# Attention phase of a graph layer on Trainium2: fp32 products of a step side by side, the sums of K as a column beside V and KV, bias products over all 128 rows

## The chip, the core and the metric

The kernel runs on one core of a Trainium2 chip. The metric is the device time of one execution, in microseconds (us). Before the change it is 2248.41 us, the median of 3 runs (2247.18 to 2248.95).

## What is computed

A layer over 2500 tokens of 512 features (padded to 20 tiles of 128): a relational graph layer over 42500 edges, linear attention with 8 heads, and a mixture of 8 experts with the best two of each token. All in fp32. The attention part, which the change touches, is:

```python
xn = layernorm(x)
z = layernorm(xn) * ln_gamma + ln_beta
q, k, v = heads(z @ qkv_w.T + qkv_b)
q, k = elu(q) + 1, elu(k) + 1
kv = einsum('bhnd,bhne->bhde', k, v)
k_sum = sum(k, over tokens)
out = einsum('bhnd,bhde->bhne', q, kv)
normalizer = einsum('bhnd,bhd->bhn', q, k_sum)
y = (out / (normalizer + 1e-8)) @ out_w.T + out_b + xn
x = x + relu(h_self + agg) + y
```

Beside it stand `agg`, the sum over edges of transformed neighbour rows, and, in the expert part, `bet = einsum('nh,ehd->ed', ins, beta_w) / 16`, of which the attention phase does the products.

## The kernel before

The engines run own programs that meet at semaphores. First comes the relation phase: 17 weight matrices times 20 token tiles, stored to two tables in HBM. Large products are made exact enough by splitting each fp32 operand into a high and a low fp32r part: `three` (L748) issues high x high, high x low and low x high for each of 4 chunks of 128, so 12 products of 128x512. ScalarE rounds the high parts, VectorE subtracts to get the low ones.

The attention phase is a software pipeline of 44 steps (`STEPS`), each with 8 slots. `stage(it)` says which tile is at which stage: A (transposes of z; steps 1 to 40, each of the 20 tiles twice, once for K/V and once for Q), B (K and V projections, steps 2 to 21), C (K^T V, steps 3 to 22), Q (steps 22 to 41), U (steps 23 to 42), O and V (steps 24 to 44). Every engine walks the same steps and slots in program order, and does in each slot what belongs to it:

- SyncE loads `zb` (a tile of xn) for the step, weights through `load_w` (two raw buffers; a load waits until VectorE has made the low part of the block two before it), and two tiles of the beta weights in steps 2 to 16 (`load_bw`). QO's four blocks are loaded in steps 19 to 22.
- ScalarE makes the high part of each gathered pair (`hi_pair`, L588), `z_part` (slot 7: normalizes zb into zz), `xm_part` (slot 5), the evictions of K, V, Q.
- VectorE makes for each pair the one-hot selector and the low part (`st_pre`, L1141) and adds the finished product to `acc` (`st_add`, L1148); in slot order it also makes k from exp and relu, the low part of z, the normalized output, and y.
- GpSimd does nothing but gather: two indirect DMAs of 128 rows of 2 KB for each pair, into a ring of 7 pairs, waiting for the pair 7 before it to be multiplied.
- TensorE's order in a step: slot 0, K^T V (C); slot 1, K or Q projection; slot 2, one beta product, then the transposes of z (A); slot 3, V projection or transposes of q (U); slot 4, output projection (V); slot 6, the other beta product; slot 7, transposes of the output (O) and q times KV (U). Beta products run in steps 3 to 18. Gathered pairs come at the end of slots 1, 3, 5, 7 and, in most steps, 0 (`pair_of_step`, 4 or 5 a step, 196 in all), the selectors' and low parts' work on them being placed two slots ahead (`pair_after`).

K^T V accumulates over 20 tiles in PSUM bank 5, and the sums of K, by a product with two columns of ones, in bank 6. Those products, q times KV (L888) and q times the sums (L889), all transposes and the beta products (8 columns of weights) are plain fp32, each but the transposes in two passes. The bias of K, Q and the output is added by one fp32r product over 2 rows, high and low part of the bias against ones (L806).

Of the kernel before, what the change touches and what calls it, by code (L numbers as in the profile page):

```python
# [121 lines left out]
def build(nc, x, src, dst, et, w_all, b_all, gam_col, bet_col, insT, gate, rmod, gamw, betw, out,  # L122
          hh_d, ht_d, xn_d, tab_d):
    with ExitStack() as ctx:
# [73 lines left out]
        g8 = sb("g8", [NX, 2])  # L198
        psb = [ctx.enter_context(nc.psum_tensor(f"ps{i}", [P, D], F32)) for i in range(8)]

        zb, zz, xmf, kt, vt, kE = (xb[:, i, :] for i in range(6, 12))
        kR = xb[:, 34, :]
        onr = xTl[0:2, 15 * D:15 * D + P]
        bh, bl = xTl[0:2, 16 * D:17 * D], xb[0:2, 37, :]
        kvs = xb[:, 36, :].rearrange("p (k c) -> p k c", k=KC)
        ks2 = xb[:, 37, 0:2 * KC].rearrange("p (k c) -> p k c", c=2)
        nrm = xb[:, 37, 16:32]
        yb = xb[:, 38, :]
        qT = xb[:, 39, :]
        on = vt  # L210
        bw = xb[:, 12:16, :]
# [138 lines left out]
        def _(sp):  # L350
# [62 lines left out]
            def step(it, A=None, L=None, B=None, C=None, Q=None, U=None, O=None, V=None, Y=None):  # L413
                if it < 2 * NT:
                    wait(sp, "m_z", it)
                    sp.dma_start(zb, xn_d[it % NT * P:(it % NT + 1) * P, :]).then_inc(S("z_in"), 16)
                if it == 0:
                    for k in range(2):
                        load_w(sp, QV, k)
                    sp.wait_ge(S("h_ev"), NT * NQ)  # L420
                    load_b(sp, WV, 0)
                    for k in range(2, KC):
                        load_w(sp, QV, k)
                    for h in range(HB):
# [154 lines left out]
        def _(act):  # L579
# [65 lines left out]
            def step(it, A=None, L=None, B=None, C=None, Q=None, U=None, O=None, V=None, Y=None):  # L645
# [10 lines left out]
                for s in range(8):  # L656
# [90 lines left out]
        def _(pe):  # L747
# [74 lines left out]
            def step(it, A=None, L=None, B=None, C=None, Q=None, U=None, O=None, V=None, Y=None):  # L822
                for s in range(8):
                    if 3 <= it <= 18 and s in (2, 6):
                        c = 2 * (it - 3) + s // 4
                        e, k = c // KC, c % KC
                        pe.wait_ge(S(f"bw_in{c % 4}"), 16 * (c // 4 + 1))
                        pe.matmul(psb[7][0:NX, :], ibr[:, e, k, :], bw[:, c % 4, :],
                                  start=False, stop=False, skip_group_check=True).then_inc(S("bw_used"), 1)
                    if s == 0 and C is not None:  # L830
                        pe.wait_ge(S("m_k3"), C + 1)
                        pe.wait_ge(S("m_v"), C + 1)
                        for k in range(KC):
# [11 lines left out]
                    if s == 1 and Q is not None:  # L845
# [5 lines left out]
                        proj(psb[2][:], 0, QQ, "m_k", bias=1)  # L851
                    if s == 2 and A is not None:
                        pe.wait_ge(S("m_z"), A + 1)
                        wait(pe, "m_hi", A)
                        for k in range(KC):
                            a = pe.transpose(psb[4][:, k * P:(k + 1) * P], zz[:, k * P:(k + 1) * P], ident[:])  # L856
                        a.then_inc(S("m_tr"), 1)
                    if s == 3 and B is not None:
# [22 lines left out]
                    if s == 7 and U is not None:  # L881
# [14 lines left out]
            pe.wait_ge(S("zeros"), 1)  # L896
            pe.wait_ge(S("st_ad"), SA)
            for b in (5, 6):
                pe.matmul(psb[b][:], qT[:, 0:P], qT, start=True, stop=False, skip_group_check=True)
            pe.matmul(psb[7][0:NX, :], qT[:, 0:NX], qT, start=True, stop=False, skip_group_check=True)  # L900
            pe.wait_ge(S("ib_ok"), 1)
# [95 lines left out]
        def _(dve):  # L997
# [216 lines left out]
            def bias_row(j):  # L1214
                dve.wait_ge(S("b_rows"), 48)
                b = HS[0:2, j, :]
                ch(dve.tensor_copy(bh, b))
                ch(dve.tensor_tensor(bl, b, bh.bitcast(F32), ALU.subtract))
                ch(dve.tensor_scalar(bl, bl, ident[0:2, 1:2], None, ALU.mult))
                dve.scalar_tensor_tensor(HSr[0:2, j, :], bh.bitcast(F32), ident[0:2, 0:1], bl, ALU.mult, ALU.add).then_inc(S("b_row"), 1)  # L1220

            dve.memset(qT, 0.0).then_inc(S("zeros"), 1)
            dve.wait_ge(S("c_in"), 96)
# [12 lines left out]
            dve.wait_ge(S("k_id"), 1)  # L1236
            dve.tensor_copy(onr, ones[0:2, :])
            dve.wait_ge(S("rs2"), 1)
# [6 lines left out]
            def o_n(O):  # L1245
                dve.wait_ge(S("o_pe"), O + 1)
                ch(dve.tensor_scalar(nrm[:, 0:NX], psb[6][:, 0:NX], EPSN, None, ALU.add))
                ch(dve.reciprocal(nrm[:, NX:2 * NX], nrm[:, 0:NX]))
                dve.tensor_tensor(on.rearrange("p (h e) -> p h e", h=NX), psb[5][:].rearrange("p (h e) -> p h e", h=NX),
                                  nrm[:, NX:2 * NX].unsqueeze(2).to_broadcast([P, NX, D // NX]), ALU.mult).then_inc(S("o_n"), 1)  # L1250

# [7 lines left out]
            def kv_end():  # L1259
                dve.wait_ge(S("m_kv"), NT)  # L1260
                dve.wait_ge(S("b_in0"), 16 * 10)
                for k in range(KC):
                    a = dve.tensor_scalar(vt[:, k * P:(k + 1) * P], brd[:, 0, k * P:(k + 1) * P],
                                          psb[6][:, 2 * k:2 * k + 1], None, ALU.mult)
                ch(a)
                for h in range(2):
                    r = slice(64 * h, 64 * h + 64)
                    c = slice(64 * h, 64 * h + 64)
                    dve.tensor_tensor(kvs[r, :, c], psb[5][r, :].rearrange("p (k c) -> p k c", k=KC)[:, :, c],
                                      vt[r, :].rearrange("p (k c) -> p k c", k=KC)[:, :, c], ALU.add)  # L1270
                    a = dve.tensor_copy(ks2[r, :, h:h + 1], psb[6][r, 0:2 * KC].rearrange("p (k c) -> p k c", k=KC)[:, :, 0:1])
                a.then_inc(S("kvs_ok"), 1)

            def step(it, A=None, L=None, B=None, C=None, Q=None, U=None, O=None, V=None, Y=None):
# [46 lines left out]
                if it == 21:  # L1321
                    ch(dve.memset(kvs[:, :, :], 0.0))
                    ch(dve.memset(ks2[:, :, :], 0.0))

# [202 lines left out]
```

## Time and profile before

| | |
|---|---|
| median of 3 runs | 2248.41 us |
| profiled execution | 2247.53 us, its span 2245.8 us |
| mean granted TensorE clock | 0.954 |
| busy over the span | TensorE 93%, VectorE 79%, ScalarE 32%, GpSimd 60% |
| attention phase | from about 1281 to 1916 us of the span |

Times in rows are us from the span's start. A busy TensorE is not TensorE at its peak: its products are pipelined, and what one costs is the distance between starts. "idle before" is how long the engine waited ahead of an instruction, with the instruction that released it. GpSimd's 0.30 "issue" stands ahead of each of its gathers.

### The profile page before, as it was taken

Reading aid. Unit: us, or ns where it says so; the run is one execution under the profiler, and the core shown is the slowest. Engines: PE = TensorE matmul, PEld = TensorE weight load, DVE = VectorE, ACT = ScalarE, POOL = GpSimd, SP = SyncE. Lnnn points to the kernel's source line nnn. Section 1 sums busy time; section 2 is a strip of 40 time slices with the busy share of each in tenths; the row PEclk is TensorE's granted clock in tenths of the full one; section 3 lists DMA queues with packets and bytes.
Section 4 is the critical chain, followed back from the end, with each engine's and each line's share of the span. In section 5 each row is a group of like instructions: output and inputs, shape, how many; then the busy total and the mean of one; then the engine's idle time right before and its main releaser. Section 6 shows DMA issues by size and latency. Waiting matters only on the chain.

```text
span 2245.8 us, 29995 instructions
## 1 busy us (share of the span) xinstructions
PE 2079.1 (93%) x9624; PEld 1604.2 (71%) x9624; DVE 1777.4 (79%) x3576; ACT 727.6 (32%) x1022; POOL 1351.2 (60%) x1198
## 2 busy tenths in 40 slices
PE   6999899999999999999999789999899999559985
PEld 4878777777778888888888556666677777447861
DVE  5698988998888888887888778777889997784447
ACT  3200000000013333333333356656666665431110
POOL 1007777777627777777777677777777772002325
PEclk9999999999999999999999899999999999669995
DMA  5523322222137777778777867666667764334547
GB/s 206 181 104 124 106 91 91 86 90 77 50 95 230 243 247 245 222 250 241 245 230 242 225 206 234 210 212 199 208 188 214 215 206 103 140 124 151 163 147 244
DMA packets 175663, 397.79 MB, mean 177 GB/s; under 512 B 35710, under 2 KB 36094, under 8 KB 175508
## 3 DMA queue, kind: packets, MB, share of 16 engines
q0 software_dynamic: 77216, 218.64, 34.5%
q1 hardware_dynamic: 98292, 177.22, 22.3%
q8 instruction: 80, 1.31, 0.2%
q14 instruction: 75, 0.61, 0.1%
HBM read 283.21 MB, written 112.53 MB: 176 GB/s over the span
## 4 chain that ended last, share of the span: by engine, by line
PE 81%; DVE 13%; issue 2%; DMA 2%; ACT 1%; POOL 1%; DVEq 1%; SPq 0%; ACTq 0%; POOLq 0%
PE ps L750 18%; PE ps L752 18%; PE ps L751 17%; PE ps L780 7%; PE ps L781 7%; PE ps L772 5%; DVE Gr L1146 1%; DVE HS L1137 1%; DVE G L1069 1%; PE ps L806 1%; PE ps L888 1%; PE ps L962 1%; PE ps L835 1%; PE ps L856 1%; DVE G L1070 1%
## 5 line engine op out<-in xcount | busy, mean ns | idle before, releaser
L750 PE MATMUL ps<-Wh,xTh 128*128 128x512 f32 x1600 | 650.3, 406 | 15.7 <-DVE Wl L342 9.8
L752 PE MATMUL ps<-Wh,xTl 128*128 128x512 f32 x1600 | 630.6, 394 | 0.0
L751 PE MATMUL ps<-Wl,xTh 128*128 128x512 f32 x1600 | 629.6, 393 | 0.0
L553 POOL DMA_INDIRECT G<-h_heads,tbl x366 | 460.7, 1259 | 208.2 <-issue 120.4
L528 POOL DMA_INDIRECT table_scratch<-msg x333 | 330.8, 993 | 221.0 <-DVE msg L1076 119.7
L597 ACT ACTIVATE spp<-G 128x1024 fp32r<-128x1024 f32 x232 | 245.3, 1059 | 417.2 <-PE ps L781 213.4
L750 PEld LDWEIGHTS ps<-Wh,xTh 128*128 128x128 f32 x1600 | 303.5, 190 | 93.2 <-DVE Wl L342 10.7
L752 PEld LDWEIGHTS ps<-Wh,xTl 128*128 128x128 f32 x1600 | 303.1, 189 | 66.8
L751 PEld LDWEIGHTS ps<-Wl,xTh 128*128 128x128 f32 x1600 | 303.9, 190 | 60.9
L1137 DVE TENSOR_TENSOR HS<-ps,brd 128x512 f32<-128x512 f32 x320 | 220.3, 688 | 156.0 <-PE ps L752 146.1
L1152 DVE TENSOR_TENSOR acc<-ps,acc 128x512 f32 x372 | 254.4, 684 | 102.6 <-PE ps L781 93.9
L553 POOL DMA_INDIRECT G<-h_tails,tbl x210 | 251.0, 1195 | 76.0 <-issue 58.2
L1146 DVE TENSOR_TENSOR Gr<-G,spp 128x1024 fp32r<-128x1024 f32 x232 | 282.6, 1218 | 11.0 <-ACT spp L597 10.8
L780 PE MATMUL ps<-spp,ohr 128*128 128x512 f32 x548 | 225.3, 411 | 29.6 <-DVE Gr L1146 20.2
L553 POOL DMA_INDIRECT xb<-h_tails,tbl x162 | 197.5, 1219 | 59.0 <-issue 44.8
L338 ACT ACTIVATE Wh<-Wraw 128x512 fp32r<-128x512 f32 x80 | 49.7, 624 | 563.9 <-DMA Wraw<-in_w_all 444.6
L781 PE MATMUL ps<-Gr,ohr 128*128 128x512 f32 x464 | 184.0, 397 | 0.0
L780 PEld LDWEIGHTS ps<-spp,ohr 128*128 128x128 f32 x548 | 103.9, 190 | 69.1 <-DVE Gr L1146 31.6
L566 POOL DMA_INDIRECT HS<-xn_scratch,fts x47 | 45.3, 963 | 153.8 <-PE ps L962 98.3
L772 PE MATMUL ps<-G 128*128 128x372 f16 x666 | 121.1, 322 | 0.0
L1143 DVE TENSOR_TENSOR ohr<-iotaf,tbl 128x256 fp32r<-128x256 f32 x274 | 115.1, 420 | 0.0
L1090 DVE TENSOR_SCALAR G<-G 128x128 f16<-128x128 f16 x333 | 110.2, 331 | 0.0
(284 smaller groups left out, 3124.8 us busy)
## 6 DMA issues: line engine op xcount, KB each, us to landing
h_heads<-HS SPq DMA_DIRECT2D x160, 256.0 KB, 2.0
h_tails<-HS SPq DMA_DIRECT2D x160, 256.0 KB, 3.6
Wraw<-in_w_all SPq DMA_DIRECT2D x84, 256.0 KB, 4.0
xb<-xn_scratch SPq DMA_DIRECT2D x60, 256.0 KB, 3.9
h_heads<-Wraw SPq DMA_DIRECT2D x47, 256.0 KB, 2.0
xb<-in_betw SPq DMA_DIRECT2D x32, 256.0 KB, 3.8
G<-h_heads,tbl POOLq DMA_INDIRECT x366, 4.5
table_scratch<-msg POOLq DMA_INDIRECT x333
```

Of the source, the lines that this page charges most:

```text
L528: pool.indirect_dma_start(out=tab_d, out_offset=bass.IndirectOffsetOnAxis(ap=adr[:, c:c + 1], axis=0), in_=pay[:, c, :], in_offset=None).t ...
L553: pool.indirect_dma_start(out=raw(st)[:, j, :], out_offset=None, in_=hh_d if st < SH else ht_d, in_offset=bass.IndirectOffsetOnAxis(ap=tbl ...
L597: act.activation(high(st), raw(st), ACT.Copy).then_inc(S("st_hi"), 1)
L750: a = pe.matmul(ps, lh(k), rh(k), start=first and k == 0, stop=False)
L751: a = pe.matmul(ps, lh(k), rl(k), start=False, stop=False)
L752: a = pe.matmul(ps, ll(k), rh(k), start=False, stop=k == KC - 1)
L772: a = pe.matmul(psb[5 + j][:, 0:TH], so_p[:, c % SO, j, :], so_t[:, c % SO, :], start=c == 0, stop=c == EC - 1)
L780: pe.matmul(ps, hot(st)[:, j, :], high(st)[:, j, :], start=j == 0, stop=False)
L781: a = pe.matmul(ps, hot(st)[:, j, :], low(st)[:, j, :], start=False, stop=j == 1)
L1137: dve.tensor_tensor(to, psb[i % HB][:], brd[:, q % 2, :], ALU.add).then_inc(S("h_ev"), 1)
L1146: dve.tensor_tensor(low(st), raw(st), high(st).bitcast(F32), ALU.subtract).then_inc(S("st_lo"), 1)
L1152: dve.tensor_tensor(acc[:, bass.ds(col, D)], pair_bank(st)[:], acc[:, bass.ds(col, D)], ALU.add).then_inc(S("st_ad"), 1)
```

## The change

On TensorE, slot 7's pair comes first in its slot instead of last; K^T V, both beta products of the step and the transposes of z come one after the other in slot 0. With q times KV at the end of slot 7, all plain fp32 work of a step but the transposes of q stands in one block. To feed it, ScalarE's `z_part` is moved from slot 7 to slot 2.

V gets two columns of ones behind each chunk of 128 (`vx`), so that one product of 130 columns gives K^T V and the sums of K; KV and the sums are kept in the same way (`kvs` with 130 columns), so that q times both is one product too. Banks 5 and 6 become one tensor of 1024 columns (`ps56`, seen as `pkv`). The second memset and L836, L889 go. The normalizer is read from the columns 128 and 129 of each chunk.

The bias products run over 128 rows: row 0 holds the high part, row 1 the low part, the others are multiplied by zero; the rows are loaded to all partitions and prepared there.

```diff
-        onr = xTl[0:2, 15 * D:15 * D + P]
+        onr = xTl[:, 15 * D:15 * D + P]
-        kvs = xb[:, 36, :].rearrange("p (k c) -> p k c", k=KC)
-        ks2 = xb[:, 37, 0:2 * KC].rearrange("p (k c) -> p k c", c=2)
+        pkv = ps56[:].rearrange("p (k c) -> p k c", k=KC)
+        kvs = xbf[:, 36 * D:36 * D + KC * (P + 2)].rearrange("p (k c) -> p k c", k=KC)
+        vx = xbf[:, 38 * D:38 * D + KC * (P + 2)].rearrange("p (k c) -> p k c", k=KC)
...
-                        sp.dma_start(HS[0:2, j, :], b_all[m:m + 1, :].to_broadcast([2, D])).then_inc(S("b_rows"), 16)
+                        sp.dma_start(HS[:, j, :], b_all[m:m + 1, :].to_broadcast([P, D])).then_inc(S("b_rows"), 16)
...
+                    if s == 2 and it < 2 * NT:
+                        z_part(it)
...
-                        act.activation(vt, psb[3][:], ACT.Copy).then_inc(S("m_v"), 1)
+                        act.activation(vx[:, :, 0:P], psb[3][:].rearrange("p (k c) -> p k c", k=KC), ACT.Copy).then_inc(S("m_v"), 1)
...
-                    if s == 7 and it < 2 * NT:
-                        z_part(it)
...
-                    pe.matmul(ps, onr, HSr[0:2, bias, :], start=True, stop=False)
+                    pe.matmul(ps, onr, HSr[:, bias, :], start=True, stop=False)
...
-                    if 3 <= it <= 18 and s in (2, 6):
-                        c = 2 * (it - 3) + s // 4
-                        e, k = c // KC, c % KC
-                        pe.wait_ge(S(f"bw_in{c % 4}"), 16 * (c // 4 + 1))
-                        pe.matmul(psb[7][0:NX, :], ibr[:, e, k, :], bw[:, c % 4, :],
-                                  start=False, stop=False, skip_group_check=True).then_inc(S("bw_used"), 1)
+                    st = pair_of_step(it, s)
+                    if s == 7 and st is not None:
+                        pair(st)
                     if s == 0 and C is not None:
                         pe.wait_ge(S("m_k3"), C + 1)
                         pe.wait_ge(S("m_v"), C + 1)
                         for k in range(KC):
                             c = slice(k * P, (k + 1) * P)
-                            pe.matmul(psb[5][:, c], kt[:, c], vt[:, c], start=False, stop=False, skip_group_check=True)
-                            a = pe.matmul(psb[6][:, 2 * k:2 * k + 2], kt[:, c], ones[:, 0:2], start=False, stop=False, skip_group_check=True)
+                            a = pe.matmul(pkv[:, k, 0:P + 2], kt[:, c], vx[:, k, :], start=False, stop=False, skip_group_check=True)
                         a.then_inc(S("m_kv"), 1)
+                    if s == 0 and 3 <= it <= 18:
+                        for c in range(2 * (it - 3), 2 * (it - 2)):
+                            e, k = c // KC, c % KC
+                            pe.wait_ge(S(f"bw_in{c % 4}"), 16 * (c // 4 + 1))
+                            pe.matmul(psb[7][0:NX, :], ibr[:, e, k, :], bw[:, c % 4, :],
+                                      start=False, stop=False, skip_group_check=True).then_inc(S("bw_used"), 1)
+                    if s == 0 and A is not None:
+                        pe.wait_ge(S("m_z"), A + 1)
+                        wait(pe, "m_hi", A)
+                        for k in range(KC):
+                            a = pe.transpose(psb[4][:, k * P:(k + 1) * P], zz[:, k * P:(k + 1) * P], ident[:])
+                        a.then_inc(S("m_tr"), 1)
...
-                            pe.matmul(psb[5][:, c], qT[:, c], kvs[:, k, :], start=(k == 0), stop=(k == KC - 1), skip_group_check=True)
-                            a = pe.matmul(psb[6][:, 2 * k:2 * k + 2], qT[:, c], ks2[:, k, :], start=(k == 0), stop=(k == KC - 1), skip_group_check=True)
+                            a = pe.matmul(pkv[:, k, 0:P + 2], qT[:, c], kvs[:, k, :], start=k % 2 == 0, stop=k % 2 == 1, skip_group_check=True)
                         a.then_inc(S("o_pe"), 1)
-                    st = pair_of_step(it, s)
-                    if st is not None:
+                    if s < 7 and st is not None:
                         pair(st)
```

## Rows read from the trace of the kernel before

**Rows 1.** Busy time by stretch, Q stretch: us, engines busy (x instructions), clock, DMA.
```profile
1750.00:1800.00 50.00, 49.66 (x250) 38.61 (x248) 46.66 (x73) 37.13 (x58) 39.86 (x34) 1.00 0.71 212
```

**Rows 2.** GpSimd's instructions by form: xcount, busy, mean ns, idle before; K/V, then Q.
```profile
L553 POOL DMA_INDIRECT G<-h_tails,tbl x112 | 134.0, 1197 | 45.1 <-issue 31.4 <-PE ps L781 13.7
L553 POOL DMA_INDIRECT xb<-h_tails,tbl x82 | 100.5, 1225 | 31.1 <-issue 23.2 <-PE ps L781 8.0
...
L553 POOL DMA_INDIRECT G<-h_tails,tbl x88 | 105.7, 1201 | 27.3 <-issue 24.4 <-PE ps L781 2.9
L553 POOL DMA_INDIRECT xb<-h_tails,tbl x67 | 78.8, 1176 | 21.6 <-issue 18.3 <-PE ps L781 3.3
```

**Rows 3.** TensorE in order of time, a bias product: start, us, what, [idle before].
```profile
1759.49 0.39 PE L781 MATMUL ps<-xTl,ohr 128*128 128x512 f32 x1
1759.81 0.49 PE L806 MATMUL ps<-HSr,xTl 2*128 2x512 f32 x1
1760.23 0.50 PE L750 MATMUL ps<-xTh 128*128 128x512 f32 x1
1760.57 0.39 PE L751 MATMUL ps<-xTl,xTh 128*128 128x512 f32 x1
1760.80 0.39 PE L752 MATMUL ps<-xTh,xTl 128*128 128x512 f32 x1
```

**Rows 4.** All engines in order of time, step 14: K^T V and the pair behind it.
```profile
1488.74 0.38 PE L835 MATMUL ps<-xb 128*128 128x128 f32 x2
...
1488.95 0.28 PE L836 MATMUL ps<-ones,xb 128*128 128x2 f32 x2
...
1489.16 1.21 DVE L1146 TENSOR_TENSOR Gr<-G,xTh 128x1024 fp32r<-128x1024 f32 x1
...
1490.44 0.49 PE L780 MATMUL ps<-xTh,xTl 128*128 128x512 f32 x1
```

**Rows 5.** TensorE in order of time, same step: a beta product and transposes.
```profile
1495.84 1.02 PE L828 MATMUL ps<-xb 128*8 128x512 f32 x2
1496.79 0.66 PE L856 MATMUL ps<-ident,xb 128*128 128x128 f32 x4
1497.20 0.47 PE L750 MATMUL ps<-Wh,xTh 128*128 128x512 f32 x1
```

**Rows 6.** All engines in order of time, same step: ahead of the slot-7 pair.
```profile
1501.28 0.69 DVE L1152 TENSOR_TENSOR acc<-ps,acc 128x512 f32 x1 [3.08 <-PE ps L781]
...
1502.01 1.02 PE L828 MATMUL ps<-xb 128*8 128x512 f32 x2
...
1503.49 0.50 PE L780 MATMUL ps<-xTh,xTl 128*128 128x512 f32 x1 [0.46 <-DVE Gr L1146]
```

**Rows 7.** VectorE, SyncE's queue and ScalarE, each in order of time, step 22.
```profile
1616.40 0.68 DVE L342 TENSOR_TENSOR Wl<-Wraw,Wh 128x512 fp32r<-128x512 f32 x1
...
1617.94 1.22 DVE L1146 TENSOR_TENSOR Gr<-G,xTh 128x1024 fp32r<-128x1024 f32 x1
...
1617.49 0.43 SPq L416 DMA_DIRECT2D xb<-xn_scratch  x1
...
1615.94 0.60 ACT L670 ACTIVATE xb<-ps 128x512 f32<-128x512 f32 x1 [2.32 <-PE ps L752]
...
1622.24 0.81 ACT L620 ACTIVATE xb<-xb,nb,rs 128x512 f32<-128x512 f32 x1 [0.32 <-DMA xb<-xn_scratch]
...
1628.04 0.63 ACT L338 ACTIVATE Wh<-Wraw 128x512 fp32r<-128x512 f32 x1 [4.47 <-DMA Wraw<-in_w_all]
```

**Rows 8.** Engines in order of time near the last pairs: gather, high part, low part.
```profile
1868.58 0.96 POOL L553 DMA_INDIRECT xb<-h_tails,tbl  x1 [0.30 <-issue]
...
1871.31 1.76 POOL L553 DMA_INDIRECT xb<-h_tails,tbl  x1 [0.30 <-issue]
...
1877.52 1.06 ACT L597 ACTIVATE xTh<-xb 128x1024 fp32r<-128x1024 f32 x1 [1.74 <-DMA xb<-h_tails,tbl]
...
1883.64 1.22 DVE L1146 TENSOR_TENSOR xTl<-xb,xTh 128x1024 fp32r<-128x1024 f32 x1
```

More of the change, by code:

```diff
@@ L198, in build @@
         g8 = sb("g8", [NX, 2])
-        psb = [ctx.enter_context(nc.psum_tensor(f"ps{i}", [P, D], F32)) for i in range(8)]
-        zb, zz, xmf, kt, vt, kE = (xb[:, i, :] for i in range(6, 12))
-        kR = xb[:, 34, :]
-        onr = xTl[0:2, 15 * D:15 * D + P]
-        bh, bl = xTl[0:2, 16 * D:17 * D], xb[0:2, 37, :]
-        kvs = xb[:, 36, :].rearrange("p (k c) -> p k c", k=KC)
-        ks2 = xb[:, 37, 0:2 * KC].rearrange("p (k c) -> p k c", c=2)
+        psb = [ctx.enter_context(nc.psum_tensor(f"ps{i}", [P, D], F32))[:] for i in range(5)]
+        ps56 = ctx.enter_context(nc.psum_tensor("ps56", [P, 2 * D], F32))
+        psb += [ps56[:, 0:D], ps56[:, D:2 * D], ctx.enter_context(nc.psum_tensor("ps7", [P, D], F32))[:]]
+        pkv = ps56[:].rearrange("p (k c) -> p k c", k=KC)
+        zb, zz, xmf, kt, on, kE = (xb[:, i, :] for i in range(6, 12))
+        kR = xb[:, 34, :]
+        onr = xTl[:, 15 * D:15 * D + P]
+        bh, bl = xTl[:, 16 * D:17 * D], xb[:, 37, :]
+        xbf = xb[:, :, :].rearrange("p a d -> p (a d)")
+        kvs = xbf[:, 36 * D:36 * D + KC * (P + 2)].rearrange("p (k c) -> p k c", k=KC)
+        vx = xbf[:, 38 * D:38 * D + KC * (P + 2)].rearrange("p (k c) -> p k c", k=KC)
         nrm = xb[:, 37, 16:32]
@@ L209, in build @@
         qT = xb[:, 39, :]
-        on = vt
         bw = xb[:, 12:16, :]
@@ L851, in step @@
                         proj(psb[2][:], 0, QQ, "m_k", bias=1)
[L852 to L857, printed above, removed]
                     if s == 3 and B is not None:
@@ L887, in step @@
                             c = slice(k * P, (k + 1) * P)
-                            pe.matmul(psb[5][:, c], qT[:, c], kvs[:, k, :], start=(k == 0), stop=(k == KC - 1), skip_group_check=True)
-                            a = pe.matmul(psb[6][:, 2 * k:2 * k + 2], qT[:, c], ks2[:, k, :], start=(k == 0), stop=(k == KC - 1), skip_group_check=True)
+                            a = pe.matmul(pkv[:, k, 0:P + 2], qT[:, c], kvs[:, k, :], start=k % 2 == 0, stop=k % 2 == 1, skip_group_check=True)
                         a.then_inc(S("o_pe"), 1)
-                    st = pair_of_step(it, s)
-                    if st is not None:
+                    if s < 7 and st is not None:
                         pair(st)
             pe.wait_ge(S("h_ev"), NT * NQ)
-            pe.wait_ge(S("zeros"), 1)
+            pe.wait_ge(S("zeros"), 2)
             pe.wait_ge(S("st_ad"), SA)
             for b in (5, 6):
-                pe.matmul(psb[b][:], qT[:, 0:P], qT, start=True, stop=False, skip_group_check=True)
-            pe.matmul(psb[7][0:NX, :], qT[:, 0:NX], qT, start=True, stop=False, skip_group_check=True)
+                pe.matmul(psb[b][:], on[:, 0:P], on, start=True, stop=False, skip_group_check=True)
+            pe.matmul(psb[7][0:NX, :], on[:, 0:NX], on, start=True, stop=False, skip_group_check=True)
             pe.wait_ge(S("ib_ok"), 1)
@@ L1215, in bias_row @@
                 dve.wait_ge(S("b_rows"), 48)
-                b = HS[0:2, j, :]
+                b = HS[:, j, :]
                 ch(dve.tensor_copy(bh, b))
                 ch(dve.tensor_tensor(bl, b, bh.bitcast(F32), ALU.subtract))
-                ch(dve.tensor_scalar(bl, bl, ident[0:2, 1:2], None, ALU.mult))
-                dve.scalar_tensor_tensor(HSr[0:2, j, :], bh.bitcast(F32), ident[0:2, 0:1], bl, ALU.mult, ALU.add).then_inc(S("b_row"), 1)
-            dve.memset(qT, 0.0).then_inc(S("zeros"), 1)
+                ch(dve.tensor_scalar(bl, bl, ident[:, 1:2], None, ALU.mult))
+                dve.scalar_tensor_tensor(HSr[:, j, :], bh.bitcast(F32), ident[:, 0:1], bl, ALU.mult, ALU.add).then_inc(S("b_row"), 1)
+            dve.memset(on, 0.0).then_inc(S("zeros"), 1)
+            dve.memset(vx[:, :, P:P + 2], 1.0).then_inc(S("zeros"), 1)
             dve.wait_ge(S("c_in"), 96)
@@ L1236, in _ @@
             dve.wait_ge(S("k_id"), 1)
-            dve.tensor_copy(onr, ones[0:2, :])
+            dve.tensor_copy(onr, ones[:])
             dve.wait_ge(S("rs2"), 1)
@@ L1246, in o_n @@
                 dve.wait_ge(S("o_pe"), O + 1)
-                ch(dve.tensor_scalar(nrm[:, 0:NX], psb[6][:, 0:NX], EPSN, None, ALU.add))
+                ch(dve.tensor_scalar(nrm[:, 0:NX].rearrange("p (k c) -> p k c", k=KC), pkv[:, :, P:P + 2], EPSN, None, ALU.add))
                 ch(dve.reciprocal(nrm[:, NX:2 * NX], nrm[:, 0:NX]))
-                dve.tensor_tensor(on.rearrange("p (h e) -> p h e", h=NX), psb[5][:].rearrange("p (h e) -> p h e", h=NX),
-                                  nrm[:, NX:2 * NX].unsqueeze(2).to_broadcast([P, NX, D // NX]), ALU.mult).then_inc(S("o_n"), 1)
+                dve.tensor_tensor(on.rearrange("p (k h e) -> p k h e", k=KC, h=2),
+                                  pkv[:, :, 0:P].rearrange("p k (h e) -> p k h e", h=2),
+                                  nrm[:, NX:2 * NX].rearrange("p (k h) -> p k h", h=2).unsqueeze(3).to_broadcast([P, KC, 2, D // NX]),
+                                  ALU.mult).then_inc(S("o_n"), 1)
             def y(O):
@@ L1262, in kv_end @@
                 for k in range(KC):
-                    a = dve.tensor_scalar(vt[:, k * P:(k + 1) * P], brd[:, 0, k * P:(k + 1) * P],
-                                          psb[6][:, 2 * k:2 * k + 1], None, ALU.mult)
+                    a = dve.tensor_scalar(on[:, k * P:(k + 1) * P], brd[:, 0, k * P:(k + 1) * P],
+                                          pkv[:, k, P:P + 1], None, ALU.mult)
                 ch(a)
@@ L1268, in kv_end @@
                     c = slice(64 * h, 64 * h + 64)
-                    dve.tensor_tensor(kvs[r, :, c], psb[5][r, :].rearrange("p (k c) -> p k c", k=KC)[:, :, c],
-                                      vt[r, :].rearrange("p (k c) -> p k c", k=KC)[:, :, c], ALU.add)
-                    a = dve.tensor_copy(ks2[r, :, h:h + 1], psb[6][r, 0:2 * KC].rearrange("p (k c) -> p k c", k=KC)[:, :, 0:1])
+                    dve.tensor_tensor(kvs[r, :, c], pkv[r, :, c], on[r, :].rearrange("p (k c) -> p k c", k=KC)[:, :, c], ALU.add)
+                    a = dve.tensor_copy(kvs[r, :, P + h:P + h + 1], pkv[r, :, P:P + 1])
                 a.then_inc(S("kvs_ok"), 1)
@@ L1322, in step @@
                     ch(dve.memset(kvs[:, :, :], 0.0))
-                    ch(dve.memset(ks2[:, :, :], 0.0))
             for st in FIRST:
```

## The prediction

> **What bounds the kernel now.** I read the granted clock first, then the busy time by stretch, then the attention phase (1290 to 1915 us) in order of time, engine by engine, then what GpSimd waits for. The change lies in that phase alone. It is a loop of 44 steps: in steps 2 to 21 TensorE computes K and V of a token tile and adds K^T V (the K/V stretch, about 1303 to 1612); in steps 22 to 43 it computes Q, the attention product and the output product (the Q stretch). Steps 0 to 40 also carry 196 gathered edge pairs: GpSimd fetches two tiles for each, ScalarE makes the high part, VectorE the selector and low part, TensorE multiplies, VectorE adds.
>
> In the Q stretch TensorE is busy 49.7 of 50 us, and VectorE 46.7 [rows 1]. That isn't all: GpSimd's gathers take 1.20 us plus 0.30 us of issue each, and over 1303 to 1612 GpSimd waited for TensorE for 21.7 us in 15 waits, over 1640 to 1873 for 6.2 us in 15 waits [rows 2]. A wait holds the usual 0.30, so the true slack is 21.7 - 4.5 = 17.2 us in the K/V stretch and 1.7 us in the Q stretch. In the Q stretch three engines are full at once, and a faster TensorE meets GpSimd at once.
>
> **Part 1, bias products over 128 rows.** Around a product over 2 rows the starts stand at 1759.49, 1759.81, 1760.23 and 1760.57, 1.08 us for three intervals; plain neighbours start 0.23 apart, as at 1760.57 and 1760.80 (11 such intervals follow) [rows 3]. With 128 rows nothing differs from a plain product: 0.69. Saved: 0.39 each, 60 times. The preparation of the bias (four VectorE operations, three times) keeps its 512 columns, hence its time; its loads grow from 4 KB to 256 KB each, three of them, at about 1272, with TensorE not yet in the phase. I take 0, with 1.5 us of loss as the other bound.
> A rule speaks against this part: the Trainium skill, TensorE: Matmul & The Clock Gate, section LDWEIGHTS, says that a weight load over 32 rows takes as long as one over 128, since columns count. By that the part would save nothing. The Trainium skill, TensorEngine Tiling (Array Packing), section Key Properties, says that a change of tiling mode drains TensorE, and with that the row agrees.
>
> **Part 2, sums of K as a column beside KV.** Eight calls run from 1488.74 to 1490.44, 1.70 us; the two passes of the first 128-column product take 0.21 [rows 4]. Four products of 130 columns, two passes each, should take 4 x 0.225 = 0.90. If only the 0.15 of the 2-column passes went, it would be 1.10. I take 0.90, as both pass and weight load then keep their rate: 0.80 saved a step, at most. The same holds for Q with KV. VectorE's normalizer reads the same number of elements: 0.
>
> **Part 3, fp32 work side by side.** Beta product (M=8): 0.95 to the next start; four transposes: 0.41 to the next start [rows 5]. In the K/V stretch the second beta product of a step, at slot 6, costs nothing today: it starts at 1502.01, and TensorE waits anyway until 1503.49, because VectorE, woken at 1501.28 by the end of the slot-3 pair, must add, select and subtract before the slot-7 pair [rows 6]. Moved to slot 0 it is paid: +0.90. That wait of TensorE stays; its cover is gone. So a step with beta products (16 of them) changes by -0.80 (sums) -0.39 (bias) -0.15 (transposes 0.41 to 0.35, and 0.09 as the product after a change of kind starts some 0.32 behind the last instead of 0.23, as in rows 3) +0.90 = -0.44: **-7.0 us**.
> The 4 K/V steps without them have another limit: the slot-0 pair needs VectorE's low part, which ends at 1489.16 + 1.21 = 1490.37, just where TensorE gets to it (1490.44) [rows 4]. New fp32 block 0.90 + 0.35 = 1.25, short of 1.63: the saving of the sums pays only for the transposes. Left: 0.41 + 0.09 + 0.39 = 0.89, times 4: **-3.6 us**. K/V stretch: **-10.6 us**, within GpSimd's 17.2.
>
> **Part 4, z_part from slot 7 to slot 2 of ScalarE.** In most steps it is free, as ScalarE waits for K or Q right behind it (2.32 us ahead of 1615.94, even in this step) [rows 7]. Not in step 22. SyncE's queue: load_w(QO, 2) of step 21 waits for the low part of QO's first block (VectorE, slot 1 of step 22, 1616.40), and the load of zb for step 22 stands behind it at 1617.49; ScalarE could start on it only at 1622.24, released by the transfer [rows 7]. Today that is slot 7. At slot 2, ScalarE stands still until then; behind it are queued the high part of the slot-5 pair, the evictions of Q, xm_part and three more high parts. VectorE's low part of the slot-5 pair, now at 1617.94, starts at 1622.24 + 0.71 (z) + 1.00 (high part) = 1623.95: 6.0 us late, and with it the low part of QO's second block, the fourth block's load, and ScalarE's wait for that load (ended 1628.04) [rows 7]. TensorE waits; VectorE's chain sets the pace here. **+6.0 us**, bounds +3 and +7. Who also waits: GpSimd, its ring of 7 pairs being full.
>
> **Part 5, the Q stretch.** TensorE could save 0.78 (two bias products), 0.80 (sums) and 0.35 (transposes): 1.9 us of a step. The slot-7 pair, now ahead of the fp32 block, also reaches VectorE earlier. But VectorE is free for only 3.34 of 50 us [rows 1], 0.95 of a step of 14.3; and GpSimd for 1.7 in all. Beyond that TensorE can only eat GpSimd's lead. Near the end a gather that began at 1868.58 let ScalarE start at 1877.52; VectorE used the result at 1883.64, and ScalarE needs 1.06 [rows 8]: 1883.64 - 1.06 - 1877.52 = 5.0 us of lead, 4.4 for its neighbours; I take 4.5. Up to the last pair: 1.7 + 4.5 = **-6.2 us** (bounds 1.7 and 17).
> Behind the last pair only TensorE counts: one step of 1.6, one of 1.2, two bias products more: **-3.3 us**.
>
> **Sum.** -10.6 + 6.0 - 6.2 - 3.3 = -14.1 us. The profiled execution took 2247.53 us (span 2245.8), 0.9 below the median of 2248.41, which is noise here. 2247.5 - 14.1 = **2233 us** (2233.4). This kernel's runs spread over 1.8 us, so 0.2% (4.5 us) is about what can be told from no change.
>
> **Rivals.**
> A. GpSimd doesn't bind: gathers vary from 0.96 to 1.76 us [rows 8] and could keep up. Then VectorE binds: 18 steps x 0.95 = 17.2 in place of 6.2: 2247.5 - 10.6 + 6.0 - 17.2 - 3.3 = 2222. For it: gathers near 0.96 exist; against it: their mean was 1.20 to 1.23 in the K/V and 1.18 to 1.20 in the Q stretch, whatever VectorE's load.
> B. The stall of step 22 is hidden (the load comes early, or TensorE was late in any case): 2227. Against it: the order of SyncE's queue in rows 7.
> C. Rows of the array don't matter (the rule of part 1): 20 bias products in the K/V stretch and 4 at the end lose 0.39 each, 9.4 us: 2242 to 2243. Rows 3 speak against it.
> D. Slower. Gathers grow: VectorE's operations are packed closer, and GpSimd's gathers stretch beside them, up to 1.76. As all 349 gathers of the two stretches then follow each other, each 0.1 us more costs 35 us, against the slack of 17.2 + 1.7 + 4.5 + 3.3 = 26.7. It decides from 0.077 us a gather (1.50 to 1.58 with its issue); at 0.12 it gives 2247.5 + 41.9 - 26.7 = 2263. Against it: the mean is the same within 2% (1.21 and 1.19) in the K/V stretch, where VectorE waits 3 us at a time [rows 6], and in the Q stretch, where it is full [rows 1, 2]. The Trainium skill, SBUF — State Buffer, section Who interferes with whom, says that a VectorE operation with two SBUF inputs contends with GpSimd instructions that read SBUF. That would be the mechanism of D, and nothing in the sum uses it.
> E. Savings meet waits I haven't listed (SyncE, evictions), and the stall costs its upper bound: between 2243 and 2252, no change to be told.
>
> **How the numbers follow.** Forecast, a Q stretch bound by GpSimd, with the stall of step 22: 0.47. A: 0.18. B: 0.10. C: 0.04. D: 0.11. E: 0.10. The time is that of the likeliest. The forecast's own spread is 2226 to 2240 (sums at 1.10 a step: +3; stall at 3 or 7; lead 2 to 7). The range must take in most of A and B and the near part of E: 2217 to 2246. Faster by over 0.2%: the forecast, A, B and most of C, 0.78; within: E and a rest, 0.11; slower: D, 0.11.
>
> **What would show it.** (1) Starts around a bias product 0.23 apart. (2) KV and Q-KV in about 0.9 us. (3) Step distance in the K/V stretch down by 0.44 where beta products run, and TensorE's wait ahead of the slot-7 pair up by about 1 us. (4) In step 22 ScalarE's operation on zb, at slot 2, released by the transfer of zb, and TensorE idle for some 6 us more. (5) In the Q stretch GpSimd never waiting, ScalarE waiting for gathers, step distance about 14.0. If GpSimd still waits there and steps take 13.4, A holds; if gathers average over 1.28 us, D does; if the stall is missing, B. The forecast is wrong, above all, if the mean gather isn't what this trace shows.

## The result and the profile after

The changed kernel took 2224.16 us in the median of 4 runs (2221.97 to 2227.82), the kernel before, run beside it, 2248.68 us. The ratio is 0.9895, with a 95% interval of 0.9881 to 0.9910: 24.5 us less, where 14.1 us were forecast. The profiled execution took 2221.97 us (span 2220.2), 25.6 less than that of before. In the code after, lines 780/781 of the kernel before are 783/784, 806 is 809, 828 is 841, 856 is 847, 1146 is 1149 and 1309 is 1314; 835 is now K^T V with its sums, and 893 Q with KV.

Busy time by stretch, changed kernel. Columns: window, its length, then busy us (x instructions) of TensorE, its weight loads, VectorE, ScalarE and GpSimd, the granted clock, the DMA share, GB/s. The 1750 row answers to [rows 1].
```profile
1400.00:1500.00 100.00, 90.05 (x397) 64.23 (x397) 76.24 (x110) 61.77 (x93) 75.44 (x66) 1.00 0.72 219
...
1600.00:1650.00 50.00, 35.79 (x154) 27.13 (x152) 44.02 (x74) 32.55 (x50) 40.25 (x33) 0.86 0.70 211
...
1750.00:1800.00 50.00, 46.58 (x238) 37.72 (x237) 48.51 (x77) 37.16 (x58) 39.34 (x36) 1.00 0.72 216
```
TensorE has fallen from 49.66 to 46.58 us of 50; VectorE has risen from 46.66 to 48.51. TensorE is no longer the full engine of the Q stretch.

TensorE in order of time, a step of the Q stretch (answers to [rows 3]) and then slot 7 and slot 0 of a K/V step ([rows 4 to 6]).
```profile
1752.99 1.06 PE L893 MATMUL ps<-xb 128*128 128x130 f32 x8
1753.89 0.60 PE L847 MATMUL ps<-ident,xb 128*128 128x128 f32 x4
...
1755.05 0.40 PE L784 MATMUL ps<-Gr,ohr 128*128 128x512 f32 x1
1755.29 0.39 PE L809 MATMUL ps<-HSr,xTl 128*128 128x512 f32 x1
1755.52 0.40 PE L753 MATMUL ps<-xTh 128*128 128x512 f32 x1
...
1477.72 0.50 PE L783 MATMUL ps<-spp,ohr 128*128 128x512 f32 x1 [1.42 <-DVE Gr L1149]
...
1478.76 1.06 PE L835 MATMUL ps<-xb 128*128 128x130 f32 x8
1479.75 1.88 PE L841 MATMUL ps<-xb 128*8 128x512 f32 x4
1481.56 0.66 PE L847 MATMUL ps<-ident,xb 128*128 128x128 f32 x4
```
Starts around the bias product stand 0.24 and 0.23 apart, so the 0.39 is gone. Q with KV begins at 1752.99 and the next block at 1753.89: 0.90. K^T V, with beta products behind it, takes 0.99 (1478.76 to 1479.75). The two beta products fill 1.81 of slot 0, and TensorE's wait ahead of the slot-7 pair is 1.42 instead of 0.46: the cover that moved away.

**A ledger by steps.** Once in each step VectorE makes the low part of z (line 1309 before, 1314 after; 40 times). Its start times in the two traces show where the gain arose. "Gain" is before minus after.

| mark | before | after | gain |
|---|---|---|---|
| #1 | 1301.41 | 1300.55 | 0.9 |
| #4 | 1350.33 | 1344.28 | 6.1 |
| #21 | 1610.05 | 1595.50 | 14.6 |
| #22 | 1626.44 | 1617.44 | 9.0 |
| #24 | 1657.84 | 1643.21 | 14.6 |
| #40 | 1887.45 | 1867.73 | 19.7 |
| end | 2247.53 | 2221.97 | 25.6 |

Three things stand in it: 5.2 us from #1 to #4, where the forecast had some 2; a stall of 5.6 at #22; and 5.6 gained again by #24. From #4 to #16 most beta steps (those with beta products) take 15.29 to 15.35 us against 15.76 to 15.83, and over all twelve the mean is 0.45 less, where 0.44 was forecast.

The stall, changed kernel: ScalarE, VectorE, TensorE and GpSimd, each in order of time (answers to [rows 7]).
```profile
1607.13 0.81 ACT L623 ACTIVATE xb<-xb,nb,rs 128x512 f32<-128x512 f32 x1 [9.73 <-DMA xb<-xn_scratch]
...
1608.92 1.23 DVE L1149 TENSOR_TENSOR Gr<-G,xTh 128x1024 fp32r<-128x1024 f32 x1 [5.53 <-ACT xTh L600]
...
1610.20 0.80 PE L783 MATMUL ps<-xTh,xTl 128*128 128x512 f32 x1 [7.16 <-DVE Gr L1149]
...
1602.93 0.95 POOL L556 DMA_INDIRECT xb<-h_tails,tbl  x1 [0.30 <-issue]
1604.19 0.95 POOL L556 DMA_INDIRECT xb<-h_tails,tbl  x1 [0.30 <-issue]
1605.45 0.96 POOL L556 DMA_INDIRECT xb<-h_tails,tbl  x1 [0.31 <-issue]
1606.71 0.95 POOL L556 DMA_INDIRECT xb<-h_tails,tbl  x1 [0.30 <-issue]
1607.97 0.97 POOL L556 DMA_INDIRECT G<-h_tails,tbl  x1 [0.31 <-issue]
```
ScalarE waited 9.73 us for zb, VectorE 5.53 behind it, TensorE 7.16: the stall as forecast. The last rows are what the forecast had overlooked: GpSimd, which it took to be the next limit, did not stop. It ran five gathers with nothing but its issue time between, and all of them at its shortest duration.

### The profile page after: what moved, and what is told of

Read it like the earlier page. It is cut to its first block, busy times and chain, and to the rows that moved or that the text cites. A ratio compares the mean times of both kernels' runs of the same rounds, so it can differ in the third digit from the quotient of the medians.

```text
span 2220.2 us, 29355 instructions
## 1 busy us (share of the span) xinstructions
PE 2018.4 (91%) x9304; PEld 1571.9 (71%) x9304; DVE 1779.3 (80%) x3576; ACT 731.1 (33%) x1022; POOL 1347.4 (61%) x1198
## 4 chain that ended last, share of the span: by engine, by line
PE 73%; DVE 15%; POOL 3%; issue 3%; DMA 3%; ACT 1%; DVEq 1%; SPq 0%; ACTq 0%; POOLq 0%
PE ps L753 17%; PE ps L755 17%; PE ps L754 17%; PE ps L783 6%; PE ps L784 6%; PE ps L775 5%; DVE Gr L1149 2%; POOL G L556 2%; PE ps L841 1%; DVE HS L1140 1%; DVE G L1072 1%; DVE xTl L1149 1%; POOL xb L556 1%; DVE acc L1155 1%; PE ps L965 1%
## 5 line engine op out<-in xcount | busy, mean ns | idle before, releaser
L753 PE MATMUL ps<-Wh,xTh 128*128 128x512 f32 x1600 | 642.3, 401 | 15.9 <-DVE Wl L345 9.6
L341 ACT ACTIVATE Wh<-Wraw 128x512 fp32r<-128x512 f32 x80 | 49.7, 624 | 562.8 <-DMA Wraw<-in_w_all 462.3
L556 POOL DMA_INDIRECT xb<-h_tails,tbl x162 | 192.5, 1188 | 52.9 <-issue 45.0
L1146 DVE TENSOR_TENSOR ohr<-iotaf,tbl 128x256 fp32r<-128x256 f32 x274 | 115.9, 423 | 0.0
```

What stands on the lines that cost most here:

```text
L556: pool.indirect_dma_start(out=raw(st)[:, j, :], out_offset=None, in_=hh_d if st < SH else ht_d, in_offset=bass.IndirectOffsetOnAxis(ap=tbl ...
L753: a = pe.matmul(ps, lh(k), rh(k), start=first and k == 0, stop=False)
```

## The experiments

Theory at the start: the Q stretch is bound by VectorE rather than by GpSimd alone; the stall of step 22 is given back; a beta product in slot 0 costs 0.90 a step. The rival is the forecast: GpSimd bounds, the stall is paid.

**Part 1 alone (e1_bias).** The kernel before with the rows of the bias products changed, and nothing else:
```diff
-                pe.matmul(ps, onr, HSr[0:2, bias, :], start=True, stop=False)
+                pe.matmul(ps, onr, HSr[:, bias, :], start=True, stop=False)
```


> The kernel before with part 1 alone (bias products over all 128 rows). Theory T (VectorE bounds the Q stretch, GpSimd only keeps pace): 20 K projections shorten by 0.39 us, 7.8 us, and the 40 bias products of the Q stretch give 0.78 a step up to VectorE's free 0.95, some 11 us more: about 2230 us. Rival G (GpSimd bounds the Q stretch, as forecast): 7.8 plus at most 5: about 2236 us. Rival C (rows do not matter): 2248 us and starts around the bias product still 1.08 and 0.69 us.

Measured: 2231.29 us, ratio 0.9917 (0.9904 to 0.9931): 17.6 us less than before, near the theory's 2230. From #1 to #21 it needs 301.3 us against 308.6: 7.3 of the 7.8 that 20 K projections at 0.39 should give. From #26 to #38 its mean step is 14.16 us, against 14.66 before and 14.11 in the changed kernel: parts 2 and 3 add almost nothing there. So most of what the change brings can be had by this part alone.

**Parts 1 and 2, without 3 and 4 (e2_noside).** The changed kernel with the old places:
```diff
-                    if s == 0 and 3 <= it <= 18:
-                        for c in range(2 * (it - 3), 2 * (it - 2)):
+                    if 3 <= it <= 18 and s in (2, 6):
+                        c = 2 * (it - 3) + s // 4
...
-                    if s == 2 and it < 2 * NT:
+                    if s == 7 and it < 2 * NT:
                         z_part(it)
```
(The transposes of z return to slot 2, the slot-7 pair to the end of its slot.)

> The changed kernel with part 3 and part 4 undone: bias over 128 rows and the sums column stay, the beta products are back in slots 2 and 6, the transposes of z in slot 2, ScalarE's z in slot 7. Theory T (the second beta product was hidden in the wait ahead of the slot 7 pair and is paid in slot 0): each of 16 steps shortens by 0.39 + 0.80 = 1.2 instead of 0.43, so the K/V stretch is some 12 us shorter than in the changed kernel unless GpSimd caps it (its free time there was 17 us): 2212 to 2220 us, and no 5.5 us stall in step 22. Rival (side by side is itself the gain): slower than the changed kernel, 2228 to 2235 us.

Measured: 2223.90 us, ratio 0.9890 (0.9875 to 0.9905), the same as the changed kernel. The theory missed: most K/V steps take 15.34 to 15.38 us, as with part 1 alone (15.34 to 15.41). The 0.80 that the block gave up became a new wait. TensorE in order of time, this kernel:
```profile
1481.14 0.50 PE L783 MATMUL ps<-spp,ohr 128*128 128x512 f32 x1 [0.46 <-DVE Gr L1147]
...
1482.18 1.06 PE L838 MATMUL ps<-xb 128*128 128x130 f32 x8
1483.86 0.50 PE L783 MATMUL ps<-xTh,xTl 128*128 128x512 f32 x1 [0.62 <-DVE Gr L1147]
```
The pair behind the KV block needs VectorE's next low part, and a shorter block only reaches that wait sooner. The forecast had seen this limit in the four steps without beta products ("just where TensorE gets to it"). So in the old order the sums column saves nothing in a step whose slot 0 has a gathered pair. In the three that have none, #9, #13 and #18, K^T V is followed by the projection, and the step is 0.9 shorter (15.65 to 15.69 against 16.55 to 16.62). Together, parts 3 and 4 bring no time at the end, but part 3 changes what part 2 is worth, as the next run shows.

**Part 2 alone undone (e8_split).** The changed kernel with the sums as products of their own again:
```diff
-                            a = pe.matmul(pkv[:, k, 0:P + 2], kt[:, c], vx[:, k, :], ...)
+                            pe.matmul(pkv[:, k, 0:P], kt[:, c], vx[:, k, 0:P], ...)
+                            a = pe.matmul(pkv[:, k, P:P + 2], kt[:, c], vx[:, k, P:P + 2], ...)
```
(and the same for Q with KV). It ran beside the changed kernel itself, e9_after.

> The changed kernel with part 2 alone undone: the sums are again products of 2 columns of their own, beside the 128-column ones (KV with K's sums, and Q with both). Taken out of the order of before, the sums bought nothing in the K/V stretch (step distance 15.36 with and 15.37 without). Theory T (in slot 0, with both beta products and no wait behind it, the block is on the path): 0.8 more a step, K/V steps 16.1 to 16.2 us instead of 15.34, and the end some 5 to 12 us later, since the Q stretch makes part of it up: 2229 to 2236 us. Rival (the sums are hidden here too): 2223 to 2226 us with steps of 15.34.

> The changed kernel itself again, to stand beside the two below on one chip: 2224 us give or take 3, ratio near 0.9895.

Measured: 2242.35 us against 2226.23 for the changed kernel (ratios to before 0.9976 and 0.9907). Most K/V beta steps take 16.05 to 16.13 us, 0.78 more. In this order the block of slot 0 lies wholly on the path, as beta products and transposes behind it give VectorE its time. The expected 5 to 12 were too few: none of it was made up later, and 16.1 us stand at the end.
```profile
1487.26 0.38 PE L835 MATMUL ps<-xb 128*128 128x128 f32 x2
1487.48 0.28 PE L836 MATMUL ps<-xb 128*128 128x2 f32 x2
...
1489.03 1.88 PE L842 MATMUL ps<-xb 128*8 128x512 f32 x4
1490.85 0.66 PE L848 MATMUL ps<-ident,xb 128*128 128x128 f32 x4
1491.26 0.48 PE L783 MATMUL ps<-xTh,xTl 128*128 128x512 f32 x1
```
From 1487.26 to 1489.03 are 1.77 us for the eight calls, 0.78 more than the 0.99 above, and the pair at 1491.26 waits for nothing.

**The second beta product back in slot 6 (e4_bw6, and again e10_bw6).**
```diff
-                    if s == 0 and 3 <= it <= 18:
-                        for c in range(2 * (it - 3), 2 * (it - 2)):
+                    if s in (0, 6) and 3 <= it <= 18:
+                        for c in (2 * (it - 3) + s // 6,):
```


> The changed kernel with the second beta product of a step back in slot 6, ahead of the pair that TensorE waits 1.42 us for. Theory T (it costs 0.90 a step in slot 0 and nothing in slot 6): 16 x 0.9 = 14 us if no other engine binds, less where GpSimd does, whose free time left is some 10 us: 2212 to 2218 us, and the step distance in the K/V stretch goes from 15.34 to 14.5 to 15.0 us. Rival (side by side saves the drain that a lone product costs): no change or slower, 2224 to 2230 us.

> The kernel with the second beta product in slot 6 again, beside the changed kernel on the same chip. If its 4.6 us are real: 2219 to 2221 us, 3 to 6 below the changed kernel. If they were chance: within 2 us of it.

Measured: 2219.51 us, ratio 0.9863 (0.9848 to 0.9878); the second time 2221.55, ratio 0.9886, beside 2226.23 for the changed kernel on the same chip. Both times 4.7 us better, though less than the 2212 to 2218 expected: this beats both kernels. The step distance is 14.41 to 14.48 in most steps up to #15, 0.87 less a step, but then 14.4 to 15.7 up to #20. GpSimd's instructions over 1400 to 1600 us, the changed kernel and then this one (count, busy, mean ns, idle before by releaser):
```profile
L556 POOL DMA_INDIRECT G<-h_tails,tbl x73 | 89.1, 1220 | 27.5 <-issue 18.9 <-PE ps L784 8.6
L556 POOL DMA_INDIRECT xb<-h_tails,tbl x55 | 65.3, 1187 | 20.3 <-issue 14.8 <-PE ps L784 5.5
```
```profile
L556 POOL DMA_INDIRECT G<-h_tails,tbl x75 | 89.4, 1192 | 22.9 <-issue 21.6 <-PE ps L784 1.2
L556 POOL DMA_INDIRECT xb<-h_tails,tbl x56 | 72.3, 1291 | 17.1 <-issue 15.8 <-PE ps L784 1.2
```
The gaps that ended with TensorE have shrunk from 14.1 us (18 of them) to 2.4 (8). Each holds the usual 0.30 of issue, so 8.7 us of true waiting have become none. The gathers themselves grew from a mean of 1206 ns to 1234 over both forms, 3.7 us over 131 of them. What is left, 5.0 us, is about what came through: some 14 us were saved on TensorE (16 times 0.87), and GpSimd's stream let 4.7 pass.

**The stall taken away (e3_z22, e7_best).** ScalarE's operation on zb stays in slot 2, but for step 22 goes back to slot 7; e7_best has the beta product in slot 6 as well.
```diff
-                    if s == 2 and it < 2 * NT:
+                    if s == 2 and it < 2 * NT and it != 22:
                         z_part(it)
...
+                    if s == 7 and it == 22:
+                        z_part(it)
```


> The changed kernel with ScalarE's z of step 22 alone back in slot 7, which takes the 5.5 us stall away. Rival as forecast (the stall is paid whole): 5.5 us less, 2218.7 us. Theory T (the stall is given back, since it moves TensorE's slow clock off the Q projection and the rings fill meanwhile: steps 23 and 24 were 5.6 us shorter): within 1.5 us of the changed kernel, 2223 to 2225 us, with step 22 near 16.4 us and steps 23 and 24 near 15.7 us again.

> A candidate: the changed kernel with the second beta product in slot 6 and ScalarE's z of step 22 in slot 7. Theory G (GpSimd's stream, which had no wait left from 1400 us on with the beta product in slot 6, sets the end): the stall's 5.5 us are not won, 2218 to 2221 us. Rival (the stall is on the path once the K/V stretch is shorter): 2214 us.

Measured: 2226.91 us (0.9906, 0.9890 to 0.9921) and 2220.18 us (0.9876, 0.9854 to 0.9898). Neither is faster than its twin with the stall, 2224.16 and 2219.51. In e3_z22, #22 comes 21.94 - 16.38 = 5.6 us sooner behind #21; from #22 to #28 it needs 84.8 us, the changed kernel 80.6, so 4.2 of the 5.6 are lost again by #28 and 5.1 by #40. (The two traces stand at 1698.24 and 1698.07 at #28, as that of e3_z22 was 1.5 us later at #21.) The stall exists, but it is not paid.

**Who bounds the Q stretch (e5_lowhalf, e6_plain, e56_both).** From pair 109 of this phase on (step 23): VectorE lighter, GpSimd lighter, both. e5_lowhalf leaves out the low part of the second tile of each pair, and TensorE multiplies its high part twice; e6_plain fetches 128 fixed rows in place of the second gather. So the sums of these kernels are not those of the layer, and only their times count.
```diff
+                h = slice(0, 1) if st >= SA + 109 else slice(0, 2)
-                dve.tensor_tensor(low(st), raw(st), high(st).bitcast(F32), ALU.subtract).then_inc(S("st_lo"), 1)
+                dve.tensor_tensor(low(st)[:, h], raw(st)[:, h], high(st)[:, h].bitcast(F32), ALU.subtract).then_inc(S("st_lo"), 1)
```
```diff
+                    if j == 1 and st >= SA + 109:
+                        pool.dma_start(out=raw(st)[:, j, :], in_=ht_d[0:P, :]).then_inc(landed, 16)
+                        continue
```


> The changed kernel with VectorE lighter in the Q stretch: in the last 87 pairs the low part is made of the first tile only, and TensorE multiplies the second tile's high part in its place (so TensorE has the same work, and these sums lack the low part of half of the rows). VectorE loses 0.57 us a pair, 2.8 us of a 14.2 us step; the gathers are untouched. Theory V (VectorE alone bounds the Q stretch): the step goes to TensorE's need of some 13.3 us, 0.9 a step over 17 steps, 15 us less: about 2209 us. Theory G (GpSimd's gathers, at 1.43 us each with their issue, bound the run from step 23 on): only what the gathers shorten when VectorE is less busy, 0 to 5 us: 2219 to 2224 us.

> The changed kernel with GpSimd lighter in the Q stretch: in the last 87 pairs the second tile is fetched by a plain DMA of 128 fixed rows in place of the gather (so these sums are of the wrong rows; VectorE, ScalarE and TensorE have the same work, the DMA rings the same bytes). Theory V (VectorE alone bounds): 2223 to 2225 us, no change. Theory G (GpSimd alone bounds): step distance to VectorE's 14.15 or below, with 5 to 10 us less: 2214 to 2219 us. If both are full (VectorE 49.3 of 50 us busy, GpSimd without a wait), each alone gives at most 2 to 4 us: 2220 to 2222 us.

> Both edits together: half of the low parts and the second gather of the last 87 pairs left out as in the two kernels beside it. Where VectorE and GpSimd bound the Q stretch together, this gives far more than the sum of the two alone: the step goes to TensorE's 13.3 us, about 15 us less, 2209 us. Where one of them alone bounds, it gives what that one's kernel gives.

Busy time over 1750 to 1800, one row for each of the three, in that order:
```profile
1750.00:1800.00 50.00, 48.39 (x245) 39.22 (x245) 41.88 (x80) 39.54 (x61) 38.87 (x37) 1.00 0.76 229
```
```profile
1750.00:1800.00 50.00, 47.03 (x241) 38.19 (x240) 49.08 (x79) 36.44 (x54) 30.87 (x34) 1.00 0.67 216
```
```profile
1750.00:1800.00 50.00, 50.00 (x261) 42.11 (x260) 43.54 (x86) 40.34 (x64) 30.05 (x38) 1.00 0.75 240
```

| kernel | us | mean step, #26 to #38 | full engine |
|---|---|---|---|
| before | 2248.7 | 14.66 | TensorE, 49.7 of 50 |
| after | 2224.2 | 14.11 | VectorE 48.5, and GpSimd |
| e6_plain | 2219.9 | 13.68 | VectorE, 49.1 |
| e5_lowhalf | 2208.2 | 13.21 | GpSimd, no gap beyond its issue time |
| e56_both | 2198.8 | 12.79 | TensorE, 50.0 |

With GpSimd relieved, VectorE sets 13.68, which is 0.98 below before; rival A had worked out 0.95. With VectorE relieved, GpSimd sets the pace, yet at a faster one: its gathers became shorter. GpSimd's instructions of the kernel before and of the changed kernel over 1640 to 1850, and of e5_lowhalf over 1640 to 1820:
```profile
L553 POOL DMA_INDIRECT G<-h_tails,tbl x80 | 96.1, 1201 | 24.8 <-issue 22.2 <-PE ps L781 2.6
L553 POOL DMA_INDIRECT xb<-h_tails,tbl x60 | 70.7, 1178 | 19.4 <-issue 16.1 <-PE ps L781 3.3
```
```profile
L556 POOL DMA_INDIRECT G<-h_tails,tbl x82 | 95.3, 1163 | 25.0 <-issue 23.2 <-PE ps L784 1.8
L556 POOL DMA_INDIRECT xb<-h_tails,tbl x63 | 71.8, 1140 | 19.2 <-issue 17.4 <-PE ps L784 1.8
```
```profile
L556 POOL DMA_INDIRECT G<-h_tails,tbl x72 | 77.4, 1074 | 21.9 <-issue 21.0 <-PE ps L785 0.9
L556 POOL DMA_INDIRECT xb<-h_tails,tbl x60 | 64.0, 1067 | 18.3 <-issue 17.4 <-PE ps L785 0.9
```
The 1.8 us are six gaps of 0.30, so GpSimd waits for nobody either in the changed kernel or in e5_lowhalf. No single one of my theories is right alone. Theory V had e6_plain at no change; it gave 4 to 6 us. It met e5_lowhalf's time (2209 against 2208) for a wrong reason: it expected TensorE to bind there, and GpSimd does. Theory G had e5_lowhalf at 0 to 5; it gave 16. The two bounds lie 0.4 us of a step apart, and the one that binds, GpSimd's, moves with VectorE's load. I had put e56_both at 2209; it gave 2199, as TensorE alone needs 12.8 a step and not 13.3.

## Why the prediction was right in direction and too small

The time, 2224, lies inside the range of 2217 to 2246, but outside the 2226 to 2240 that the forecast gave its own mechanism. That it was covered is owed to rivals A (2222) and B (2227), for which the range had been made wider.

**Part 1 was right** in its mechanism and price: 0.24 and 0.23 between starts, 7.3 of 7.8 us in the K/V stretch of e1_bias. So rival C, that the rows of a product don't matter, falls: by it e1_bias would have stayed at 2248. The Trainium skill, *TensorE: Matmul & The Clock Gate*, section LDWEIGHTS, says that a weight load of fewer rows is no shorter; the traces agree for the load itself (181 ns over 2 rows, 188 over 128), but the 0.39 arose between products. The Trainium skill, *TensorEngine Tiling (Array Packing)*, section Key Properties, says that a change of tiling mode drains TensorE; the longer distances fit that, and no run here shows that a drain is their cause.

**Part 2 was right** at 0.90 for the block (0.99 with beta products behind it). Its 0.80 a step is on the path of every step only in the new order (e8_split, +0.78), and in the old one hidden wherever slot 0 has a pair (e2_noside).

**Part 3, K/V stretch: the size was off.** Forecast -10.6, measured -14.6 at #21. Of this, 0.9 stood at #1 already, where the traces of all the kernels here differ by up to 4.8. From #4 to #21 the gain is 8.5, and the forecast's prices (14 times 0.44, 3 times 0.89) give 8.8. From #1 to #4 it is 5.2, and they give 1.8. There, before the change, TensorE stood waiting 1.77 and 0.69 us ahead of the K projections at 1318.71 and 1334.21, for VectorE, which was then making the bias rows, and the transposes and beta products came behind that wait; now they lie ahead of the projection, and the waits are 0.29 and none. Another 1.6 us is TensorE's clock: behind those waits the granted clock fell in the kernel before (0.66 over 1335 to 1340, 1.00 in the changed kernel), and nine distances between starts, from 1335.20 on, made 3.64 us in place of 2.07. The rows on which the forecast rested were all from step 14, where nothing of this shows. The waits go with the order of the products: e1_bias and e2_noside, which keep the old one, have them still (1.79 and 0.70, 1.80 and 1.68 us) and need 48.3 and 50.1 us from #1 to #4, the kernel before 48.9, the changed one 43.7 and e6_plain, with the same code there, 45.2. That the second beta product is paid in slot 0 was right, and worth undoing.

**Part 4, the stall: this is the step that failed.** "+6.0 us" was right as a local time (5.6) and wrong as a term of the sum. The forecast held two things at once: that GpSimd bounds the Q stretch, and that a stall of ScalarE, VectorE and TensorE just ahead of it costs its full length. It joined them by "Who also waits: GpSimd, its ring of 7 pairs being full", and that did not happen. GpSimd did not stop (rows of 1602 to 1608): between #21 and #22 it began 15 gathers, in e3_z22, which has no stall, 11. A stall costs the end only if the bounding engine stops too; here GpSimd's lead grew by what the others lost, and the others used it up later.

How they did is seen in e3_z22 and not in the ledger. The two short steps behind the stall, 12.87 and 12.90 us against 15.68 and 15.72 before, are nearly as short without it: 13.67 and 12.90 in e3_z22, 14.46 and 12.90 in e1_bias. What these two steps lost before the change was in part TensorE's clock: behind waits of 2.90 and 1.43 us it was granted at 0.50, the level of 1.2 GHz, over 1625 to 1630, and at 0.57 over 1645 to 1650, with products starting 0.43 apart in place of 0.23. So the 5.6 at #24 is no repayment of the stall: without one, these two steps gain 4.8. The stall itself is paid back more slowly: from #21 to #24 e3_z22 needs 42.95 us against 47.71, 4.8 less, and from #24 to #28 it needs 3.4 more, with no gap of GpSimd beyond its issue time in either trace between 1600 and 1873. The slow clock does not hide a gain of e3_z22: in the changed kernel the clock fell while TensorE stood idle in the stall (0.72 over 1605 to 1610, 0.50 over 1610 to 1615), and e3_z22, with a granted clock of 0.93 over 1600 to 1650 against 0.86 here, ended no sooner. Rival B ("hidden") had the right outcome by the wrong way: the load came no earlier.

**Part 5, the Q stretch: right in kind.** From #24 to #40, behind the stall and the two short steps, the gain is 5.1 us, where -6.2 was forecast. GpSimd did bind, but not by a fixed price: its gathers fell from 1201 and 1178 ns to 1163 and 1140 (over 1640 to 1850). Rival D expected the opposite sign of a busier VectorE and did not come about in the changed kernel; a small case of it is e4_bw6, with 28 ns more a gather in the K/V stretch. Rival A named the second bound rightly, 0.4 us a step away. Behind #40 5.8 us were gained, not 3.3 (the terms that the forecast names for this end, 1.6, 1.2 and two bias products at 0.39, make 3.6): 3.5 up to the last bias product (1911.20 before, 1887.94 after), and 2.3 behind the attention phase, where no code differs. From #40 to the end, kernels with the same code there vary by more than that (352.5 to 355.2 us in the traces of after, e3_z22, e4_bw6 and e7_best, by span), so 2.3 is not a gain to be explained.

Put together: -14.1, less the stall's 6, less 4 for the first steps, gives -24; with 1.1 less in the Q stretch and 2.5 more behind it, -25.5, against 25.6 between the two profiled executions. Of all this, part 1 alone gives 17.6. On top of it, part 2 in the old order gives 7 by the medians and 2 by the profiled executions (2226.47 and 2224.60), a size that these runs leave open, and parts 3 and 4 nothing; with the second beta product left in slot 6, they give 4.7 more.

## What to carry to other kernels

Before a stall enters a sum, ask whether the engine that bounds the following stretch stands still in it; if that engine runs on, the stall is only a loan. An edit's worth depends on what waits behind it: 0.80 us a step were worth little in one order and 16 us in the other, so look for the wait that ends right behind the block that is shortened, and keep work in a wait that has to be there anyway. And read a few steps at the start of a loop too, not only one in its middle.

## What was unexpected of the hardware

A product over 2 rows between products over 128 costs 0.39 us at its edges, and 60 of them made 17.6 us. GpSimd's gathers have no fixed duration: five in a row took 0.95 to 0.97 us while VectorE stood idle for 5.53 us (1602.93 to 1608.94), the mean was 1.07 with VectorE at 42 of 50 us and 1.15 at 48.5. It isn't VectorE's busy share alone, since before the change, with VectorE at 46.7 of 50, the mean was 1.19. It is in part the subtraction that makes a pair's low part (L1146 before, 1.2 us each): e5_lowhalf halves that operation and no other of VectorE's, and the mean fell from 1.15 to 1.07. The trace before fits: over 1303 to 1870, the 48 gathers that ran beside none of it took 0.98 us in the mean, the 171 that ran beside it for at least 0.5 us took 1.38. Which other operations stretch a gather, and why the mean fell from 1.19 to 1.15 with the change, stays open; no run took them apart.
